# The recurrence layer's first sequence, begun inside the gated experts' last two sequences

## The chip, the cores and the metric

One Trainium2 chip, one of its cores. The metric is the device time of one execution in microseconds; lower is better. The kernel before took 852.6 us (median of 3 runs, 851.83 to 853.53).

## What is computed

Four layers over x of 8 sequences x 512 tokens x 128 channels, each as x = x + layernorm(layer(layernorm(x))): block attention, gated experts (8 experts, 2 taken, and a shared one), a recurrence layer with its own two norms and a feed-forward part, and ReLU experts (15, 3 taken). The change lies between the second and the third:

```python
def _L0_ffn_ref(x, router, experts_gate, ...):
    coef = ...                                  # top 2 of a softmax over 8
    gate, up = x @ experts_gate, x @ experts_up
    return sum(coef * ((silu(gate) * up) @ experts_down)) + shared_out

def wkv(w, u, k, v):                            # over tokens
    w = -exp(w)
    p = maximum(pp, u + k);  e1 = exp(pp - p);   e2 = exp(u + k - p)
    y = (e1 * aa + e2 * v) / (e1 * bb + e2)
    p2 = maximum(pp + w, k); e1b = exp(pp + w - p2); e2b = exp(k - p2)
    aa, bb, pp = e1b * aa + e2b * v, e1b * bb + e2b, p2

def _L1_attn_ref(x, ...):
    xn = layer_norm(x, ln1_g, ln1_b); xx = token_shift(xn)
    k, v, sr = mixed(xn, xx) @ Wk, ... @ Wv, sigmoid(... @ Wr)
    x = x + (sr * wkv(time_decay, time_first, k, v)) @ Wo
    ...                                         # second norm, feed-forward
```

Since x goes through a norm ahead of the layer and through the layer's own norm, the kernel takes two norms in a row before the keys.

## The kernel before

Each layer is a stage with one function per engine (`sync`, `gpsimd`, `scalar`, `tensor`, `vector`); every engine runs its functions of the four stages one after the other, in the order in which they are written, and semaphores are the only tie between engines. So the order within each engine's queue is written by hand. A tile of work is one sequence b (0 to 7) of 512 tokens, as 4 tiles of 128 tokens or as 128 channels x 512 tokens.

*Gated experts* (`swiglu_experts_layer`, L993 on). Per sequence 5 steps i: step 0 is the shared expert, 1 to 4 are pairs of experts. In each step TensorE makes gate and up (`gate_and_up`, six 128x512 products, L908 to L910), ScalarE the tanh (L1099), VectorE the product (`hide`, L1206 and L1216), GpSimd weighs it by the coefficients (`weigh`, L1057), and TensorE adds it two steps later through `down` (L1167). Between the steps each engine's `body` does the router of the next sequence (softmax, top 2; its coefficients go through DRAM by SyncE, `keep` and the spread of L1041), the norm on the way out of the sequence before (`out_moments`, `norm_out.take_power`, `out_apply`, `add`), and in the last sequence, b = 7, the start of the recurrence's own work for sequence 0: `take_power(0)` and `second_power(0)` on GpSimd, `second_variance(0)` and `take_moments(1)` on VectorE, `apply_x(0)`, `scale_xs(0)` and `move_xT(0)` on ScalarE, and the transposes `move_x(0)` on TensorE into bank 0. Bank 0 is the router's bank as long as there is a next sequence; bank 7 is unused in this stage.

*Recurrence* (`rwkv_layer`, L1763 on). Ahead of its loop stands a head, written out by hand. VectorE: five memsets, decay, `second_variance(1)`, scan of the maxima (`scan_top`, L2110), `subtract_top` (L2115), two clips (L2120), then `recurrence(0)` (denominators L2125, v products L2128, numerators L2130, now-products L2133), the experts' last moments, the moments of sequence 2, `output(0)` (reciprocal L2137, product L2140, gate L2144), `moments_1(0)`. ScalarE: exp of the decay, `apply_x(1)`, `scale_xs(1)`, two distances (L1932), four exps (L1937), tanh of r. GpSimd: `second_power(1)`, `past(0,0)`, `past(0,1)` (L1868 and L1873), then the experts' last power and sum. TensorE: keys of sequence 0 (`project_k`, L2017 and L2018), values and r, the experts' last `down` products (L1196), transposes and keys of sequence 1, and the projection of the output of sequence 0 (`project_x1`, L2034), which waits for VectorE's gate. Then eight bodies, all of one pattern.

## Time and profile before

| | |
|---|---|
| median of 3 runs | 852.6 us |
| lowest, highest | 851.83, 853.53 us |
| the profiled execution: time | 849.89 us |
| its span in the profile | 848.2 us |
| TensorE (PE) busy | 699.9 us, 83% |
| VectorE (DVE) busy | 674.8 us, 80% |
| ScalarE (ACT) busy | 471.7 us, 56% |
| GpSimd (POOL) busy | 460.6 us, 54% |
| granted TensorE clock, mean | 0.929 |

The profile is of one execution; its times are counted from the start of its span. The gated experts run until about 416 us, the recurrence from there to about 630. A row of a timeline gives start, duration, engine, line, operation, and what it writes and reads; in brackets stands the idle time of the engine before it and what ended it. A row of the windows gives start and end, length, then the busy time and number of instructions of PE, PEld (weight loads), DVE, ACT and POOL, the granted clock, the busy share of the DMA engines and GB/s. The granted clock is 1.00 for the 2.4 GHz level and 0.50 for 1.2 GHz.

### The profile page before, as it was taken

How to read it: one execution, taken by the hardware profiler on the slowest of the kernel's cores; microseconds unless marked ns; L12 is line 12 of the kernel's file. 1: busy time of each engine (PE TensorE's matmuls, PEld its weight loads, DVE VectorE, ACT ScalarE, POOL GpSimd, SP SyncE). 2: the span in 40 equal slices, each digit the busy share in tenths (PEclk: the TensorE clock that was granted, in tenths of full speed). 3: DMA queues.
4: the chain of work that ended last, by engine and by line, in shares of the span. 5: the costliest groups of instructions: out<-in, count | busy, mean ns of one | idle time of the engine just before them, and what ended most of it. 6: DMA issues, size and time to landing. Idle time of an engine off the chain costs nothing.

```text
span 848.2 us, 16110 instructions
## 1 busy us (share of the span) xinstructions
PE 699.9 (83%) x5728; PEld 522.5 (62%) x5728; DVE 674.8 (80%) x1807; ACT 471.7 (56%) x938; POOL 460.6 (54%) x485
## 2 busy tenths in 40 slices
PE   3878899879777788888848897887469999999996
PEld 1456677656656667777525565554457778777774
DVE  5547787866784797888788989998858998989876
ACT  4434655545455345444626667765366667776674
POOL 7524565545475366565654454553445565665554
PEclk9679999999997889999979989998789999999998
DMA  5423532382100112111100000000034345435350
GB/s 149 94 41 74 112 63 55 83 166 62 31 5 5 48 51 82 71 52 63 39 1 0 1 1 1 1 0 1 0 127 161 126 163 200 133 134 194 141 200 25
DMA packets 42288, 62.73 MB, mean 74 GB/s; under 512 B 8088, under 2 KB 33832, under 8 KB 39136
## 3 DMA queue, kind: packets, MB, share of 16 engines
q1 hardware_dynamic: 31088, 57.69, 23.0%
q10 hardware_dynamic: 11120, 4.03, 2.4%
q8 instruction: 45, 0.74, 0.4%
q14 instruction: 35, 0.29, 0.1%
HBM read 46.24 MB, written 2.47 MB: 57 GB/s over the span
## 4 chain that ended last, share of the span: by engine, by line
PE 34%; DVE 25%; POOL 13%; issue 11%; DMA 7%; ACT 7%; SPq 2%; ACTq 0%; POOLq 0%; DVEq 0%
DMA at_q_rows<-at_max_partsT 6%; PE bank L1511 6%; POOL re_weighed_low L1374 4%; PE bank L908 3%; PE bank L910 2%; PE bank L909 2%; PE bank L540 2%; DVE sw_gated L1206 2%; PE bank L2048 2%; PE bank L556 2%; PE bank L509 2%; PE bank L514 2%; SPq L256 2%; PE bank L489 2%; DVE sw_hidden L1216 2%
## 5 line engine op out<-in xcount | busy, mean ns | idle before, releaser
L297 POOL TENSOR_SCALAR_AFFINE_SELECT at_probs<-at_probs 128x512 f32<-128x512 f32 x128 | 81.1, 636 | 112.3 <-ACT at_probs L405 111.4
L649 DVE TENSOR_REDUCE at_neg_max<-bank 128x4 f32<-128x512 f32 x128 | 85.8, 685 | 59.7 <-PE bank L514 58.4
L1374 POOL TENSOR_TENSOR re_weighed_low<-re_weighed,re_weighed_high 128x512 fp32r<-128x512 f32 x63 | 85.0, 1349 | 84.0 <-ACT re_weighed_high L1440 73.9
L405 ACT ACTIVATE at_probs<-bank 128x512 f32<-128x512 f32 x128 | 75.9, 595 | 89.9 <-PE bank L540 87.9
L1594 DVE SCALAR_TENSOR_TENSOR re_weighed<-bank,b,re_coefs 128x512 f32<-128x512 f32 x120 | 87.7, 743 | 15.8 <-PE bank L910 13.4
L1440 ACT ACTIVATE re_weighed_high<-re_weighed 128x512 fp32r<-128x512 f32 x128 | 77.6, 627 | 18.9 <-DVE re_weighed L1594 9.0
L1435 ACT ACTIVATE re_weighed<-re_weighed 128x512 f32<-128x512 f32 x64 | 40.3, 629 | 46.7 <-DVE re_weighed L1594 46.7
L1057 POOL TENSOR_TENSOR sw_weighed<-sw_hidden,sw_coefs 128x512 f32<-128x512 f32 x32 | 41.2, 1287 | 45.0 <-DVE sw_hidden L1216 44.8
L540 PE MATMUL bank<-at_q_rows,at_k_rows 128*128 128x128 bf16 x512 | 51.0, 226 | 15.2 <-DMA at_q_rows<-at_max_partsT 13.2
L1370 DVE SCALAR_TENSOR_TENSOR re_weighed_low<-re_weighed,re_weighed_high 128x512 fp32r<-128x512 f32 x64 | 61.2, 956 | 0.0
L509 PE MATMUL bank<-at_mask,ident_bf 128*128 128x512 bf16 x128 | 51.9, 406 | 10.4 <-DVE at_neg_max L649 10.4
L908 PE MATMUL bank<-rer_x_high,high_w 128*128 128x512 f32 x128 | 57.1, 446 | 0.0
L1511 PE MATMUL bank<-re_weighed_high,re_high_w 128*128 128x512 f32 x127 | 50.8, 400 | 5.5 <-DVE re_weighed_low L1370 5.4
L514 PEld LDWEIGHTS bank<-at_k_rows,at_q_rows 96*128 96x128 bf16 x512 | 42.1, 102 | 17.9 <-issue 4.3
L514 PE MATMUL bank<-at_k_rows,at_q_rows 96*128 96x128 bf16 x512 | 52.7, 228 | 0.0
L540 PEld LDWEIGHTS bank<-at_q_rows,at_k_rows 128*128 128x128 bf16 x512 | 33.5, 100 | 29.2 <-DMA at_q_rows<-at_max_partsT 14.9
L910 PE MATMUL bank<-rer_x_low,high_w 128*128 128x512 f32 x128 | 50.9, 397 | 0.0
L909 PE MATMUL bank<-rer_x_high,low_w 128*128 128x512 f32 x128 | 50.7, 396 | 0.0
L1511 PE MATMUL bank<-re_weighed_high,re_low_w 128*128 128x512 f32 x127 | 50.3, 396 | 0.0
L1511 PE MATMUL bank<-re_weighed_low,re_high_w 128*128 128x512 f32 x127 | 50.1, 394 | 0.0
L1099 ACT ACTIVATE sw_tanh_gate<-bank 128x512 f32<-128x512 f32 x40 | 24.0, 603 | 43.2 <-PE bank L910 42.8
L556 PE MATMUL bank<-at_probs,at_v_wide 128*32 128x128 f32 x1024 | 43.4, 290 | 4.4 <-POOL at_probs L297 4.4
(314 smaller groups left out, 1973.5 us busy)
## 6 DMA issues: line engine op xcount, KB each, us to landing
re_coefs<-rer_coefs_kept SPq DMA_DIRECT2D x24, 1280.0 KB, 6.9
sw_coefs<-swr_coefs_kept SPq DMA_DIRECT2D x64, 128.0 KB, 2.9
at_q_rows<-at_q SPq DMA_DIRECT2D x42, 128.0 KB
at_k_rows<-at_k SPq DMA_DIRECT2D x42, 128.0 KB
w<-in_L_ffn_eW ACTq DMA_DIRECT2D x2, 960.0 KB
out<-x_tokens SPq DMA_DIRECT2D x7, 256.0 KB, 2.5
at_q_rows<-at_q SPq DMA_DIRECT2D x12, 64.0 KB
at_k_rows<-at_k SPq DMA_DIRECT2D x12, 64.0 KB
```

The lines of the kernel that those rows point to most:

```text
L297: pool.affine_select(out=slot, in_=slot, compare_op=ALU.is_ge, fill=0.0, base=0, pattern=[[0, GROUP], [1, P]], channel_multiplier=-1)\
L405: act.activation(probs[:, n % PROBS, :], key_bank[u % 2][:, :], ACT.Exp, scale=SCALE)\
L509: pe.matmul(bank[:, :], ident_bf[:, :], mask[:, :].rearrange("p (a k) -> p a k", a=1).to_broadcast([P, GROUP, P]), start=True, stop=False, ...
L514: mm = pe.matmul(tile_of(bank, j), q_rows[p][0:MAX_ROW, h, t * P:(t + 1) * P], k_rows[p][0:MAX_ROW, h, t * P:(t + 1) * P], start=False, st ...
L540: mm = pe.matmul(tile_of(key_bank[u % 2], j), k_rows[p][:, h, t * P:(t + 1) * P], q_rows[p][:, h, t * P:(t + 1) * P], start=True, stop=True)
L649: dve.tensor_reduce(neg_max[:, t, g * GROUP:(g + 1) * GROUP], score_bank[u % 2][:, :].rearrange("p (j k) -> p j k", k=P), AX.X, ALU.max, n ...
L908: pe.matmul(out, high, self.x_high[p][:, :], start=True, stop=False)
L910: return pe.matmul(out, high, self.x_low[p][:, :], start=False, stop=True)
L1374: low = engine.tensor_tensor(weighed_low[:, s, :], weighed[:, i % HIDDEN, :], weighed_high[:, s, :].bitcast(FP32), ALU.subtract)
L1440: act.activation(weighed_high[:, i % PARTS, :], weighed[:, i % HIDDEN, :], ACT.Relu).then_inc(high_done, 1)
L1511: mm = pe.matmul(sum_bank[p][:, :], weight["w2"][:, i, :], h[:, s, :], start=False, stop=(i == STEPS - 1 and j == 2), skip_group_check=True)
L1594: dve.scalar_tensor_tensor(out=u, in0=z, scalar=w["b1"][:, i:i + 1], in1=coef_slots[slot][:, (i - 1) % GROUP, :], op0=ALU.add, op1=ALU.mult)\
```

## The change

Parts of the recurrence's work for sequences 0 and 1 move from b = 7 to b = 6 of the experts, and from the recurrence's head to b = 7. No operation is added or dropped; bank 7 takes sequence 0's transposes in place of bank 0. The helpers (`past`, `distance`, `exponent`, `project_k`, `scan_top`, `subtract_top`, `clip`, `scan_denom`) keep their bodies and move out of the engine functions.

- VectorE: moments of sequence 0 from b = 6 to b = 5 (step 4), those of sequence 1 from b = 7 step 1 to b = 6 step 4; second variance of sequence 0 to b = 6 step 0. In b = 7: decay and maxima after step 1, second variance of sequence 1, difference and clips after step 2, denominators after step 4. In the head, `output(0)` goes ahead of the moments of sequence 2.
- ScalarE: apply, scaling and transposed copy of sequence 0 to b = 6. In b = 7: exp of the decay after tanh 0, apply of sequence 1 after tanh 2, distances and two exps after tanh 3, two exps after tanh 4.
- GpSimd: powers of sequence 0 to the start of b = 6; second power of sequence 1 behind its first power in b = 7, between weighings 2 and 3; `past(0,0)` after weighing 4, ahead of `add(6)`.
- TensorE: transposes of sequence 0 to b = 6 step 3; keys of sequence 0 to b = 7 step 0. In the head, values stand before the last `down` products and r behind them.

```diff
@@ gated experts, gpsimd
         def body(b, p):
-            last = b == SEQS - 1
-            if last:
+            last, before_last = b == SEQS - 1, b == SEQS - 2
+            if before_last:
                 next_front.norm.take_power(pool, 0)
                 next_front.second_power(pool, 0, first=True)
             weigh(b, 1)
...
             weigh(b, 2)
             if last:
                 next_front.norm.take_power(pool, 1)
+                next_front.second_power(pool, 1)
...
             weigh(b, 4)
+            if last:
+                next_stage().first_past(pool)
             if b >= 1:
                 add(b - 1)
@@ gated experts, scalar
-                if last and i == 2:
+                if before_last and i == 2:
                     next_front.apply_x(act, 0)
                     next_front.scale_xs(act, 0, first=True)
+                if before_last and i == 3:
+                    act.wait_ge(next_front.weights_loaded, next_front.weights_count)
+                    next_front.move_xT(act, 0, banks[7])
+                if last and i == 0:
+                    next_stage().first_decay(act)
+                if last and i == 2:
+                    next_front.apply_x(act, 1)
                 if last and i == 3:
-                    act.wait_ge(next_front.weights_loaded, next_front.weights_count)
-                    next_front.move_xT(act, 0)
+                    next_stage().first_distances(act)
+                if last and i == 4:
+                    next_stage().first_exponents(act)
                 if not first and i == 4:
                     out_apply(b - 1, 1 - p, b == 1)
@@ gated experts, tensor
-                if last and i == 3:
-                    next_front.move_x(pe, 0)
+                if before_last and i == 3:
+                    next_front.move_x(pe, 0, banks[7])
+                if last and i == 0:
+                    next_stage().first_k(pe)
@@ gated experts, vector
-                if last and i == 0:
+                if before_last and i == 0:
                     next_front.second_variance(dve, 0)
+                if before_last and i == 3:
+                    next_stage().first_fill(dve)
+                if before_last and i == 4:
+                    next_front.take_moments(dve, 1)
+                if b == SEQS - 3 and i == 4:
+                    next_front.take_moments(dve, 0)
                 if last and i == 1:
-                    next_front.take_moments(dve, 1)
-                if b == SEQS - 2 and i == 4:
-                    next_front.take_moments(dve, 0)
+                    next_stage().first_top(dve)
+                if last and i == 2:
+                    next_front.second_variance(dve, 1)
+                    next_stage().first_diff(dve)
+                if last and i == 4:
+                    next_stage().first_denom(dve)
@@ recurrence, gpsimd
-        first.second_power(pool, 1)
-        past(0, 0)
-        past(0, 1)
+        past(pool, 0, 1)
         before.last_power(pool)
         before.last_add(pool)
@@ recurrence, scalar
-        act.wait_ge(weights_loaded, weights_count)
-        act.activation(exp_decay[:, :], w["decay"][:, :], ACT.Exp).then_inc(decay_done, 1)
-        first.apply_x(act, 1)
         first.scale_xs(act, 1)
-        act.wait_ge(decay_done, 3)
-        distance(0, 0)
-        distance(0, 1)
-        for n in range(4):
-            exponent(0, n)
         gate_r(0)
@@ recurrence, tensor
-        project_k(0)
         pe.wait_ge(before.hidden_done, before.hiddens)
-        project_vr(0)
+        project(pe, 0, "wv", v_bank)
         before.last_down(pe)
+        project(pe, 0, "wr", r_bank)
         first.move_x(pe, 1)
@@ recurrence, vector
+    def first_diff(dve):
+        subtract_top(dve, 0)
+        clip(dve, 0, 0)
+        clip(dve, 0, 1)
...
-        dve.wait_ge(first.rstd_2_done, 1)
-        first.second_variance(dve, 1)
-        dve.wait_ge(decay_done, 2)
-        scan_top(0)
-        subtract_top(0)
-        for n in range(2):
-            clip(0, n)
+        dve.memset(xn2T[:, 0:1], 0.0).then_inc(filled, 1)
         recurrence(0)
         before.last_moments(dve)
+        output(0)
         first.take_moments(dve, 2)
-        output(0)
         moments_1(0)
```

## Rows read from the trace of the kernel before

**Rows 1.** Windows over experts' last sequence, head, and two short stretches at half clock

```profile
399.10:413.40 14.30, 12.98 (x74) 10.61 (x74) 12.02 (x47) 7.76 (x18) 11.26 (x13) 1.00 0.25 75
415.80:436.80 21.00, 11.26 (x36) 5.78 (x36) 16.65 (x37) 10.48 (x25) 13.12 (x12) 0.77 0.00 1
...
437.00:440.50 3.50, 3.50 (x11) 2.47 (x12) 1.47 (x5) 0.00 (x0) 0.19 (x1) 0.50 0.00 0
490.00:495.00 5.00, 5.00 (x19) 3.97 (x18) 4.79 (x18) 3.34 (x7) 1.46 (x2) 0.50 0.00 0
```

**Rows 2.** Timeline of VectorE over the head

```profile
415.08 0.69 DVE L1216 SCALAR_TENSOR_TENSOR sw_hidden<-sw_gated,bank 128x512 f32<-128x512 f32 x1
...
417.62 0.15 DVE L2222 TENSOR_SCALAR rk_decay<-rk_exp_decay 128x1 f32<-128x1 f32 x1 [1.81 <-ACT rk_exp_decay L2000]
...
423.89 1.23 DVE L2125 TENSOR_TENSOR_SCAN rk_denom<-rk_exps 128x512 f32<-128x512 f32 x1 [1.81 <-ACT rk_exps L1937]
...
425.73 1.88 DVE L2130 TENSOR_TENSOR_SCAN rk_numer<-rk_exps,rk_enter_v 128x512 f32<-128x512 f32 x1
...
431.38 3.34 DVE L2137 RECIPROCAL rk_sum_inv<-rk_sum 128x512 f32<-128x512 f32 x1
434.75 1.28 DVE L2140 TENSOR_TENSOR rk_wkv<-rk_sum_v,rk_sum_inv 128x512 f32<-128x512 f32 x1
...
438.99 0.69 DVE L2152 SCALAR_TENSOR_TENSOR rk_x<-bank,rf_xs 128x512 f32<-128x512 f32 x1 [2.23 <-PE bank L2034]
```

**Rows 3.** Timeline of TensorE over the head

```profile
416.14 1.26 PE L2017 MATMUL bank<-rf_xnT,share_wk 128*128 128x512 f32 x2 [2.77 <-DVE rk_denom L2219]
...
418.90 1.75 PE L2017 MATMUL bank<-rf_xnT,share_wv 128*128 128x512 f32 x2
...
421.35 1.02 PE L2017 MATMUL bank<-rf_xnT,share_wr 128*128 128x512 f32 x2
...
423.06 1.95 PE L1196 MATMUL bank<-down,sw_weighed 128*128 128x128 f32 x16
...
436.81 0.58 PE L2034 MATMUL bank<-rwkv_wo,rk_gated 128*128 128x128 f32 x1 [8.45 <-DVE rk_gated L2144]
```

**Rows 4.** Timeline of VectorE in the experts' last two sequences

```profile
388.57 0.69 DVE L1206 SCALAR_TENSOR_TENSOR sw_gated<-sw_tanh_gate,bank 128x512 f32<-128x512 f32 x1 [2.18 <-ACT sw_tanh_gate L1099]
...
397.65 0.68 DVE L1206 SCALAR_TENSOR_TENSOR sw_gated<-sw_tanh_gate,bank 128x512 f32<-128x512 f32 x1
...
405.87 0.16 DVE L1722 TENSOR_TENSOR rf_var<-rf_norm_rstd 128x4 f32<-128x4 f32 x1 [0.43 <-POOL rf_norm_rstd L118]
...
407.67 0.86 DVE L67 BATCH_NORM_STATS2 rf_norm_stats<-x_tokens 128x6 f32<-128x128 f32 x4
...
409.14 0.67 DVE L1206 SCALAR_TENSOR_TENSOR sw_gated<-sw_tanh_gate,bank 128x512 f32<-128x512 f32 x1
...
411.22 0.69 DVE L1206 SCALAR_TENSOR_TENSOR sw_gated<-sw_tanh_gate,bank 128x512 f32<-128x512 f32 x1 [0.69 <-ACT sw_tanh_gate L1099]
```

**Rows 5.** Timeline of GpSimd, experts and head

```profile
388.12 1.27 POOL L1049 TENSOR_TENSOR x_tokens<-x_tokens,sw_yn 128x512 f32<-128x512 f32 x1 [0.37 <-DMA sw_coefs<-swr_coefs_kept]
...
411.86 1.01 POOL L118 TENSOR_TENSOR rf_norm_rstd<-rf_norm_var_eps,minus_half 128x4 f32<-128x4 f32 x1
...
426.61 2.06 POOL L1873 TENSOR_TENSOR rk_sum<-rk_past,rk_exps 128x512 f32<-128x512 f32 x1
```

**Rows 6.** Timeline of ScalarE, experts' last sequence and head

```profile
407.70 1.64 ACT L127 ACTIVATE rf_xs<-x_tokens,rf_norm_shift,rf_norm_rstd 128x128 f32<-128x128 f32 x4
409.43 1.28 ACT L1748 ACTIVATE rf_xhat<-rf_xs,rf_rstd 128x128 f32<-128x128 f32 x4
...
422.73 2.17 ACT L1937 ACTIVATE rk_exps<-rk_args 128x512 f32<-128x512 f32 x4
```

**Rows 7.** Timeline of SyncE's queue

```profile
400.49 4.92 SPq L1041 DMA_DIRECT2D sw_coefs<-swr_coefs_kept  x8
```

**Rows 8.** The page's DMA issues: size, median us to landing

```profile
sw_coefs<-swr_coefs_kept SPq DMA_DIRECT2D x64, 128.0 KB, 2.9
```

More of the change, by code:

```diff
@@ L1108, in body @@
         def body(b, p):
-            first, last = b == 0, b == SEQS - 1
+            first, before_last, last = b == 0, b == SEQS - 2, b == SEQS - 1
             for i in range(STEPS):
@@ L1171, in body @@
         def body(b, p):
-            first, last = b == 0, b == SEQS - 1
+            first, before_last, last = b == 0, b == SEQS - 2, b == SEQS - 1
             for i in range(STEPS):
@@ L1856, in tiles, with past, first_past @@
         return ap.rearrange("p (t c) -> p t c", t=TILES)
+    def past(pool, b, n):
+        entered, passed, total = ((denom, past_1, sum_1), (numer, past_v, sum_v))[n]
+        pool.wait_ge(exps_done, 4 * b + 4)
+        pool.wait_ge(scans, 3 * b + 1 + 2 * n)
+        pool.tensor_tensor(passed[:, :], exps[:, 2, :], entered[:, 0:TOK], ALU.mult)\
+            .then_inc(past_done, 1)
+        if n == 1:
+            pool.wait_ge(now_v_done, b + 1)
+        pool.wait_ge(past_done, 2 * b + n + 1)
+        pool.tensor_tensor(total[:, :], passed[:, :], (exps[:, 3, :], now_v[:, :])[n], ALU.add)\
+            .then_inc(sums_done, 1)
+    def first_past(pool):
+        past(pool, 0, 0)
     def sync(sp):
@@ L1889, in body @@
             if after >= 1:
-                past(b + 1, 1)
+                past(pool, b + 1, 1)
             if b >= 2:
@@ L1923, in last_apply, with distance, exponent, first_decay @@
         norm_3.apply(act, SEQS - 1, lambda t: yn[:, t, :], lambda t: out3[(SEQS - 1) % 2][:, t, :])
+    def distance(act, b, n):
+        act.wait_ge(diff_done, b + 1)
+        act.activation(args[:, 2 + n, :], diff[:, :], ACT.Relu, scale=(1.0, -1.0)[n],
+                       bias=(w["first"], minus_first)[n][:, :]).then_inc(apart_done, 1)
+    def exponent(act, b, n):
+        act.wait_ge((args_done, apart_done)[n // 2], 2 * b + n % 2 + 1)
+        act.activation(exps[:, n, :], args[:, n, :], ACT.Exp, scale=(-1.0, 1.0, -1.0, -1.0)[n])\
+           .then_inc(exps_done, 1)
+    def first_decay(act):
+        act.wait_ge(weights_loaded, weights_count)
+        act.activation(exp_decay[:, :], w["decay"][:, :], ACT.Exp).then_inc(decay_done, 1)
+    def first_distances(act):
+        act.wait_ge(decay_done, 3)
+        distance(act, 0, 0)
+        distance(act, 0, 1)
+        exponent(act, 0, 0)
+        exponent(act, 0, 1)
+    def first_exponents(act):
+        exponent(act, 0, 2)
+        exponent(act, 0, 3)
     def scalar(act):
@@ new lines, in first_fill, with first_top @@
+    def first_fill(dve):
+        for col, value in ((xnT, 0.0), (top, START), (numer, 0.0), (denom, 0.0)):
+            dve.memset(col[:, 0:1], value).then_inc(filled, 1)
+    def first_top(dve):
+        dve.wait_ge(filled, 4)
+        dve.wait_ge(decay_done, 1)
+        dve.tensor_scalar(decay[:, :], exp_decay[:, :], -1.0, None, ALU.mult).then_inc(decay_done, 1)
+        dve.wait_ge(weights_loaded, weights_count)
+        dve.tensor_scalar(minus_first[:, :], w["first"][:, :], -1.0, None, ALU.mult).then_inc(decay_done, 1)
+        dve.wait_ge(decay_done, 2)
+        scan_top(dve, 0)
```

134 lines of the change are left out of this document (62 added, 72 removed).

## The prediction

> **What bounds the kernel now.** I read the windows first. In the gated experts' last sequence (sequence 7, 399.1 to 413.4) TensorE is busy 12.98 of 14.30 us and VectorE 12.02; in the stretch to the recurrence's first output projection (415.8 to 436.8) VectorE has 16.65 of 21.00 us and TensorE only 11.26, at a mean clock of 0.77 [rows 1]. So experts are bound by several engines at once, and the recurrence's head by VectorE and what it waits for. Then the timeline of VectorE over that head [rows 2]: the last hidden part of the experts starts at 415.08 and ends at 415.77; after it VectorE idles 1.81 (exp of the decay, behind ScalarE's queue), does the second variance of sequence 1, the maxima, difference and clips (418.1 to 422.1), idles 1.81 for the exps, does denominators, v products and numerators, the experts' moments, the moments of sequence 2 and the 3.34 us reciprocal, the product and the gate, which end at 436.77. TensorE waited 8.45 us for exactly that gate before the projection at 436.81 [rows 3]. So the head is 436.77 - 415.77 = 21.0 us of one VectorE queue, and all recurrence bodies start behind it.
>
> **The change, part by part.** I walk the queues in time, in the old trace's clock.
>
> Sequence 5, VectorE: the moments of sequence 0 (price as those of sequence 1 now: stats at 407.67, next work at 409.14, so 1.47 us [rows 4]) come in before sequence 6's first product. There VectorE was idle 2.18 us waiting for tanh [rows 4], so: nothing. Without that cover it would be 1.5 us.
>
> Sequence 6, GpSimd: the power of norm 0 starts when the sum of x ends (388.12 + 1.27 = 389.4 [rows 5]), its rstd is there at 390.4; the same step in sequence 7 kept VectorE idle 0.43 and took 0.48 (405.87 to 406.35 [rows 4]). VectorE is otherwise free at 389.98, so it goes on at 390.9 instead of 390.03: +0.9, and VectorE has no idle time left from there to 402, so it is paid. ScalarE gets the apply and the scaling of sequence 0 (4 x-tile activations each, 1.64 and 1.28 [rows 6]) before tanh 3: the queue gets there behind the router's exponents, by about 394, so xs to 395.6, scaling to 396.9, tanh to 397.4. Its reader, the product at 397.65 [rows 4], is itself at 398.6 by then: 1.1 us of cover. The transposes into bank 7 hold TensorE from 395.0 to 397.4; gate 4 ends at 398.8, tanh 4 at 399.4, its reader is at 401.4: cover 2. Coefficients of sequence 7 are moved at 400.6 rather than 399.0, so SyncE's spread, whose eight issues took 4.92 us from 400.49 on [rows 7] and land 2.9 after issue [rows 8], shifts by 1.6; the first slot (two issues of 0.6, then 2.9) is there by about 406.2 and the first weighing of sequence 7 is at 407.8: cover 1.6.
>
> Sequence 7, step 0: the key projection is queued on TensorE behind the down product. At full clock such a pair costs 1.71 (421.35 to 423.06 [rows 3]). Gate 0 at 400.05, down to 402.3, k to 404.0, gate 1 to 405.5; VectorE reads its tanh at 406.4: cover 0.4, and only because VectorE and ScalarE are 0.9 late too. It costs 1.4 if that cover is gone. The second variance of sequence 0 is away from here, which returns the 0.9 of sequence 6. Step 1: moments out (1.47), two column operations and the scan of the maxima in (1.2 and about 0.2, from the 1.23 of a scan and the 0.15 of the decay [rows 2]). Product 2 thus starts at 409.2 against 409.14: +0.1 so far.
>
> Step 2 is where the change pays. VectorE now waits for rstd of sequence 1. GpSimd makes it behind the weighing of step 2, which itself waits for VectorE's hidden 2 (410.6): weighing 410.6 to 411.9, power to 412.9, as now [rows 5]. VectorE, in order, stands from 410.6 to 413.0 (2.4), second variance to 413.5, difference and clips to 415.1. Queued behind it: product 3, and through it weighing 3, gate and moments. ScalarE's apply of sequence 1 waits for the shift at 413.15 and takes 1.64, then tanh 3 to 415.3. Product 3 starts at 415.3 where it started at 411.22: +4.1. Experts' moments 1.8, product 4 at 418.6, ends at 420.0 (tanh 4 ends at 418.3, behind two distances and two exps of 0.54 to 0.65 each on ScalarE [rows 6], just in time): **+4.25** against 415.77.
>
> The head after that: denominators 1.2, to 421.2. TensorE, idle since 413.4 (416.14 less 2.77 [rows 3]), starts v at 420.05. A pair was 1.71 at full clock and 2.76 (416.14 to 418.90) after 2.77 us idle; two passes at the clock 0.50 seen in 437 to 440.5 [rows 1] are 3.4. Idle is 6.7 us here, nearer to the 8.45 us case whose clock was 0.50, so I take 3.4 (bounds 1.7 and 3.4): v at 423.45. This covers up to 2.2 us of the denominators' trouble with GpSimd, whose last weighing runs beside them. Then v products 0.7, numerators (1.23 undisturbed, as the denominators' 1.23, or 1.88 beside GpSimd's sum [rows 2]; I take 1.88 since the sum of x runs then) to 426.0, now-products 0.65, last moments 1.8 to 428.4, reciprocal 3.35, product 1.3 (half of that, 0.69, undisturbed), gate 0.7: 433.75. The moments of sequence 2, 1.47 like those above, move behind the gate into the 2.23 us that VectorE waited for the projection [rows 2], free. The head is 13.75 us instead of 21.0: **-7.25**. What then could be late: the key projection of sequence 1, ahead of the output projection on TensorE (done by about 430.3), and the sum of x for sequence 7, which must be in before VectorE's add at 436.0 (GpSimd's power ends 429.9, apply 431.4, sum 432.7). Both have 3 us.
>
> Sum: +4.25 - 7.25 = **-3.0 us**. The profiled execution is 849.89 us (span 848.2), so 846.9; the median of the three runs is 852.6, 2.7 above it, so the forecast is 852.6 - 3.0 = **849.6**. Bounds: v at full clock and ports free give -6.0 (below). GpSimd's 2.06 beside 1.27 [rows 5] says 0.8 is lost per clash; one more clash on the path costs 0.8.
>
> Rules weighed against this. The stretch at 0.50 is the 1.2 GHz level and followed an idle stretch of 8.45 us [rows 1, 3]. The Trainium skill (TensorE: Matmul & The Clock Gate, "What's actually happening") says that the throttled state is the default and activity releases it; by it v is at half from its first pass, -3.0, whereas the 2.76 row would give -3.6. Beside GpSimd's operations two-input VectorE operations grew from 1.23 to 1.88 [rows 2]. The Trainium skill (SBUF — State Buffer, "Who interferes with whom") says that the later of two such operations is blocked for the whole of the other; by it the numerators and the product would pay 1.26 each, 1.3 more than I count, so -1.7 (a rival below).
>
> **Rivals.**
> *More is won.* The clock is up when v comes, or numerators and product meet no GpSimd work: v at 421.8, then 0.7 + 1.23 + 0.65 + 1.8, reciprocal at 426.1, gate ends about 430.8: -6.0, 846.6. For: after 2.77 us idle the first pair took 2.76, not 3.4 [rows 3]. Against: the idle is longer now.
> *The clock falls in sequence 6.* TensorE stands about 2 us for the new transposes. If it drops to 0.50 for 4 us, gate 4 takes 2.8 instead of 1.4, gate 0, k and gate 1 follow late: gate 1's tanh at 408 instead of 406, +1.6: -1.4, 851.2. Against: TensorE stood 1.3 of 14.3 us in sequence 7 and the clock was 1.00 throughout [rows 1].
> *The key projection of sequence 1 binds.* If TensorE stays at half from v on (last down 3.5, r 3.4, transposes 1, ScalarE 0.8, k 3.4) it reaches the output projection at 435.6 instead of 433.75: -1.2, 851.4.
> *Every clash with GpSimd blocks in full.* The numerators and the product wait out a whole GpSimd operation, 1.26 each, where rows show 0.65 and 0.6 of it: -1.7, 850.9. The section of the Trainium skill on who interferes with whom asks for this. Against: 1.88 is only half of such an operation over 1.23 [rows 2].
> *Slower: the clock stays down through sequence 7.* Place: TensorE in the experts' last sequence, where it has 13 us of work plus 1.7 of keys in 14.3 and cannot catch up. Each microsecond at 0.50 costs 0.5 once its 0.4 cover is gone. From some 6 us on the gain is nil within measurement, from about 9.5 us on (4.7 lost) it is a measurable loss; twelve would be +3, about 855. For: the clock was 0.50 through 490 to 495 with TensorE busy all of it [rows 1], so a stretch at half can go on under work. Against: there is no stretch under 1.00 in sequence 7 now.
> That the change doesn't do what it says would be a TensorE that waits for the keys' inputs in step 0; they are ready at 398.2, two microseconds ahead, so I give it nothing apart.
>
> **How the numbers follow.** Forecast (-1.8 to -4.8) 0.50; more is won 0.13; clock in sequence 6 0.11; keys of sequence 1 bind 0.07; full blocks 0.05; slower 0.14. A measurement of this kernel tells some 0.2% (1.7 us) from no change. Faster 0.63, same 0.23, slower 0.14. The range goes from just under the gain rival, 846.4, to past the two middle rivals and a little of the slow one, 853.3.
>
> **What would show it.** In the changed kernel's profile: VectorE idle about 2.4 us in the last sequence before the second variance, released by GpSimd's power; product 3 some 4 us later; no idle for decay and exps in the head; v products waiting about 2 us for TensorE; TensorE's idle before the output projection 3 to 4 us instead of 8.45; the gate's end 3 us earlier. Wrong would be: no idle at the second variance, a clock under 1.00 between 395 and 413, or recurrence bodies that give back the 3 us by another clock pattern.

## The result and the profile after

| | before | after |
|---|---|---|
| median of 9 runs each, same chip | 851.83 us (849.03 to 856.29) | 846.56 us (842.4 to 847.83) |
| ratio after to before, 95% interval | | 0.9931 (0.9909 to 0.9953) |
| profiled execution: time, span | 849.89, 848.2 us | 846.56, 844.8 us |

The change makes the kernel 0.69% faster, some 5.9 us by the ratio (4.0 to 7.8 by its interval). The forecast was 3.0 us: the right sign, and half the size. The page of the changed kernel, its head and part 1:

```profile
span 844.8 us, 16110 instructions
...
PE 702.7 (83%) x5728; PEld 523.6 (62%) x5728; DVE 670.6 (79%) x1807; ACT 471.8 (56%) x938; POOL 460.7 (55%) x485
```

The instructions are as many as before. The executions of one kernel scatter by some 5 us, so a single span can't carry a difference of 3 us. A stretch inside the profile can: the gated experts' sequences 2 to 6 keep a period of 16.8 us (16.74 to 16.80) in every profile, and I count from VectorE's step-0 product of sequence 5 in each. This product is called the mark below. In the kernel before that product is

```profile
372.52 0.69 DVE L1216 SCALAR_TENSOR_TENSOR sw_weighed<-sw_gated,bank 128x512 f32<-128x512 f32 x1
```

and in the changed kernel the first row of the next fence. Its timeline of VectorE, the lines that answer to [rows 2] and [rows 4] (start, duration, engine, line, operation, tiles, idle before and what ended it):

```profile
372.41 0.69 DVE L1234 SCALAR_TENSOR_TENSOR sw_weighed<-sw_gated,bank 128x512 f32<-128x512 f32 x1
...
390.33 0.16 DVE L1749 TENSOR_TENSOR rf_var<-rf_norm_rstd 128x4 f32<-128x4 f32 x1 [0.46 <-POOL rf_norm_rstd L118]
...
412.56 0.16 DVE L1749 TENSOR_TENSOR rf_var<-rf_norm_rstd 128x4 f32<-128x4 f32 x1 [2.36 <-POOL rf_norm_rstd L118]
...
415.00 0.69 DVE L1224 SCALAR_TENSOR_TENSOR sw_gated<-sw_tanh_gate,bank 128x512 f32<-128x512 f32 x1 [0.37 <-ACT sw_tanh_gate L1107]
...
418.52 0.69 DVE L1234 SCALAR_TENSOR_TENSOR sw_hidden<-sw_gated,bank 128x512 f32<-128x512 f32 x1
419.13 1.22 DVE L2163 TENSOR_TENSOR_SCAN rk_denom<-rk_exps 128x512 f32<-128x512 f32 x1
...
423.08 0.69 DVE L2192 TENSOR_TENSOR rk_enter_v<-rk_exps,bank 128x512 f32<-128x512 f32 x1 [2.73 <-PE bank L2054]
423.80 1.26 DVE L2194 TENSOR_TENSOR_SCAN rk_numer<-rk_exps,rk_enter_v 128x512 f32<-128x512 f32 x1
...
426.00 0.89 DVE L67 BATCH_NORM_STATS2 sw_norm_out_stats<-bank 128x6 f32<-128x128 f32 x4 [0.36 <-PE bank L1214]
...
427.48 3.35 DVE L2201 RECIPROCAL rk_sum_inv<-rk_sum 128x512 f32<-128x512 f32 x1
430.86 0.69 DVE L2204 TENSOR_TENSOR rk_wkv<-rk_sum_v,rk_sum_inv 128x512 f32<-128x512 f32 x1
431.59 0.69 DVE L2208 SCALAR_TENSOR_TENSOR rk_gated<-rk_tanh_r,rk_wkv 128x512 f32<-128x512 f32 x1
```

The new waits are there: 0.46 us before the second variance of sequence 0 (the 0.43 of [rows 4], one sequence earlier) and 2.36 us before that of sequence 1, released by GpSimd's power. The experts' last hidden part ends at 419.21, which is 46.80 after the mark; before it was 415.77, 43.25 after the mark: 3.55 later. The two idles of 1.81 in the head are gone; VectorE waits 2.73 for the values and 0.36 for the down products instead, and the gate ends at 432.28, 59.87 after the mark, where it was 64.24: 4.37 earlier.

TensorE of the changed kernel, against [rows 3]:

```profile
419.26 2.07 PE L2053 MATMUL bank<-rf_xnT,share_wv 128*128 128x512 f32 x2 [5.90 <-DVE sw_hidden L1234]
421.13 1.92 PE L2054 MATMUL bank<-rf_xnT,share_wv 128*128 128x512 f32 x2
422.83 3.12 PE L1214 MATMUL bank<-down,sw_weighed 128*128 128x128 f32 x16
...
430.06 1.02 PE L2054 MATMUL bank<-rf_xnT,share_wk 128*128 128x512 f32 x2
432.43 1.13 PE L2076 MATMUL bank<-rwkv_wo,rk_gated 128*128 128x128 f32 x8 [1.35 <-DVE rk_gated L2208]
...
439.88 2.05 PE L2090 MATMUL bank<-share_wr_ffn,rk_xn2T 128*128 128x128 f32 x16 [1.38 <-ACT rk_xn2T L1987]
```

and the windows over the head (columns as in [rows 1]):

```profile
418.80:432.30 13.50, 10.81 (x32) 6.21 (x32) 10.24 (x20) 5.44 (x14) 11.42 (x11) 0.76 0.00 0
419.00:422.80 3.80, 3.54 (x4) 1.51 (x5) 1.35 (x3) 2.66 (x8) 3.63 (x4) 0.50 0.00 0
432.40:440.00 7.60, 5.78 (x21) 3.00 (x22) 7.17 (x29) 2.97 (x7) 3.23 (x4) 1.00 0.01 2
```

The values of sequence 0, behind 5.90 us of idle time, run at the 0.50 clock (419.26 to 422.83, 3.57 us). The output projection, though, comes after 1.35 us of idle time instead of 8.45, and runs in 1.13 us instead of 2.07; values and r of sequence 1 behind it run at full clock as well (432.4 to 440.0 at 1.00). The gate projection of sequence 0 starts at 439.88, 67.47 after the mark. Before it was here, 73.72 after the mark:

```profile
446.24 2.52 PE L2048 MATMUL bank<-share_wr_ffn,rk_xn2T 128*128 128x128 f32 x16 [2.41 <-ACT rk_xn2T L1942]
```

So the head has won 6.25 us at this point: 4.37 up to the gate's end, 1.88 between the gate's end and the gate projection (7.60 us instead of 9.48). TensorE's clock acts on that second stretch through ScalarE: the copy `rk_xn2T`, for which the gate projection waits, stands in ScalarE's queue behind the tanh of r of sequence 1, and this tanh waits for TensorE's last r pass. Before and after:

```profile
443.39 0.60 ACT L1928 ACTIVATE rk_tanh_r<-bank 128x512 f32<-128x512 f32 x1 [9.24 <-PE bank L2018]
```

```profile
437.03 0.60 ACT L1983 ACTIVATE rk_tanh_r<-bank 128x512 f32<-128x512 f32 x1 [5.42 <-PE bank L2054]
```

In the kernel before this tanh starts 6.63 us behind the gate's end, in the changed one 4.75 us; the difference is the 1.88.

The last gate projection of the stage is 229.20 after the mark, before it was 235.37: 6.17, all still there (two later profiles of the changed kernel give 227.79 and 229.24). Behind it this one execution gave 2.9 us back: the last feed-forward's products fell into a stretch at half clock. The chain of waits there, after (start, us, what):

```profile
607.25 1.03 PE bank L935 x4
608.28 5.00 PE bank L2102 x6
```

and before:

```profile
613.53 0.61 PE bank L935 x4
614.14 2.67 PE bank L2060 x6
```

### The profile page after: what moved, and what is told of

It reads as the page before. It is cut to its first block, busy times and chain, and to the rows that moved or that the text cites. A ratio compares the mean times of both kernels' runs of the same rounds, so it can differ in the third digit from the quotient of the medians.

```text
span 844.8 us, 16110 instructions
## 1 busy us (share of the span) xinstructions
PE 702.7 (83%) x5728; PEld 523.6 (62%) x5728; DVE 670.6 (79%) x1807; ACT 471.8 (56%) x938; POOL 460.7 (55%) x485
## 3 DMA queue, kind: packets, MB, share of 16 engines
HBM read 46.24 MB, written 2.47 MB: 58 GB/s over the span
## 4 chain that ended last, share of the span: by engine, by line
PE 30%; DVE 27%; POOL 14%; issue 12%; DMA 8%; ACT 6%; SPq 3%; POOLq 0%; DVEq 0%; ACTq 0%
PE bank L1538 6%; DMA at_q_rows<-at_max_partsT 5%; POOL re_weighed_low L1401 4%; DVE sw_gated L1224 2%; PE bank L908 2%; PE bank L540 2%; PE bank L910 2%; PE bank L909 2%; PE bank L556 2%; SPq L256 2%; PE bank L489 2%; DMA at_k_rows<-at_k 2%; DVE sw_hidden L1234 1%; PE bank L514 1%; PE bank L509 1%
```

## The experiments

All times from one profile each are given from the same mark: the gate's end, the start of the gate projection of sequence 0 ("head"), TensorE's idle time before the output projection, and that projection's duration. The ratio is that of the timed runs to the kernel before, on one chip per batch.

| kernel | gate's end | head | idle, projection | ratio (95%) |
|---|---|---|---|---|
| before | 64.24 | 73.72 | 8.45, 2.07 | 1 |
| changed | 59.87 | 67.47 | 1.35, 1.13 | 0.9931 (0.9909 to 0.9953) |
| changed, second batch | 59.80 | 67.40 | 1.35, 1.13 | 0.9935 (0.9916 to 0.9953) |
| changed, fourth batch | 59.88 | 67.48 | 1.35, 1.13 | 0.9929 (0.9903 to 0.9956) |
| moves only | 62.57 | 72.89 | 4.90, 2.05 | 1.0015 (1.0003 to 1.0028) |
| orders only | 62.25 | 72.58 | 6.40, 2.08 | 0.9981 (0.9966 to 0.9996) |
| changed, moments of sequence 2 first | 61.83 | 70.79 | 4.13, 2.04 | 0.9978 (0.9965 to 0.9990) |
| changed, r first | 62.40 | 71.67 | 4.00, 1.71 | 0.9979 (0.9964 to 0.9995) |
| before, idle filled | 64.32 | 71.86 | 0.98, 1.16 | 0.9994 (0.9979 to 1.0010) |
| changed, power early | 57.95 | 65.55 | 1.34, 1.13 | 0.9931 (0.9916 to 0.9945) |
| changed, idle before values filled | 58.39 | 67.55 | 2.80, 2.04 | 0.9947 (0.9928 to 0.9967) |
| power early, both idles filled | 56.59 | 64.62 | 0.99, 1.16 | 0.9927 (0.9902 to 0.9953) |

**The changed kernel with the moments of sequence 2 ahead of the reciprocal again.** Is VectorE's queue the path?

```diff
         before.last_moments(dve)
+        first.take_moments(dve, 2)
         output(0)
-        first.take_moments(dve, 2)
         moments_1(0)
```

> The changed kernel with one order of VectorE's head undone: the moments of sequence 2 stand ahead of the reciprocal again. Theory A (VectorE's head is the path, and TensorE's idle time ahead of the first output projection sets the clock of what follows): the gate's end moves 1.5 us later, TensorE's idle before the projection grows from 1.35 to about 2.8, the whole is 1.5 us slower than the changed kernel if the clock holds (ratio to before 0.995) and up to 3.4 slower if it falls to 0.50 again. Theory B (the gain is made by TensorE's part alone, VectorE has slack): the same time as the changed kernel, ratio 0.993.

```profile
434.82 2.04 PE L2076 MATMUL bank<-rwkv_wo,rk_gated 128*128 128x128 f32 x8 [4.13 <-DVE rk_gated L2208]
...
443.63 3.06 PE L2090 MATMUL bank<-share_wr_ffn,rk_xn2T 128*128 128x128 f32 x16 [1.82 <-ACT rk_xn2T L1987]
```

The gate ends 1.96 us later (the 1.5 of the moments, and the product takes 1.28 instead of 0.69), TensorE has stood 4.13 us, the projection runs at half, and the head is 3.32 longer. The ratio is 0.0047 above the changed kernel's, 4.0 us. VectorE's queue is the path, and the 1.96 us there drew another 1.36 us behind it: theory A, at the dear end of what it allowed (3.4 us; 3.32 in the head, 4.0 by the times). Theory B falls.

**The kernel before with TensorE's idle filled.** What is the clock alone worth?

```diff
         pe.wait_ge(diff_done, 1)
         project_k(1)
+        for _ in range(9):
+            pe.matmul(x1_bank[:, :], shares["wk"][0][:, :], xnT[:, 1:1 + TOK], start=True, stop=True)
         project_x1(0)
```

> The kernel before, with nine throwaway passes of 128x512 into the output projection's own bank, queued on TensorE between the keys of sequence 1 and the output projection, where it stood idle for 8.45 us; no result changes. Theory A: the output projection and the values and r of sequence 1 run at the full clock (the projection 1.0 instead of 2.07 us, values 1.7 instead of 2.6), the gate projection of sequence 0 starts about 1.9 us earlier, the whole 1.9 faster than before, ratio 0.998; VectorE's gate ends where it did, at 436.8. Theory B: most of the change's gain is the clock, so ratio 0.994 or 0.995.

```profile
426.91 7.89 PE L2101 MATMUL bank<-rf_xnT,share_wk 128*128 128x512 f32 x18
435.78 1.16 PE L2034 MATMUL bank<-rwkv_wo,rk_gated 128*128 128x128 f32 x8 [0.98 <-DVE rk_gated L2146]
...
443.26 2.05 PE L2048 MATMUL bank<-share_wr_ffn,rk_xn2T 128*128 128x128 f32 x16 [1.38 <-ACT rk_xn2T L1942]
```

The gate ends where it did (64.32), the projection takes 1.16, and the gate projection starts 1.86 us earlier: the 1.9 that theory A named, and the same 1.88 that the change won behind the gate. In the timed runs the 1.9 us can't be told from nothing: 0.9994 (0.9979 to 1.0010) contains both 0.998 and no gain, but not theory B's 0.995. The clock is a part of the gain, not the gain.

**The changed kernel with GpSimd's first power of sequence 1 early.** Is the 2.36 us stall on the path?

```diff
         def body(b, p):
...
+            if last:
+                next_front.norm.take_power(pool, 1)
             weigh(b, 1)
...
             weigh(b, 2)
             if last:
-                next_front.norm.take_power(pool, 1)
                 next_front.second_power(pool, 1)
```

> The changed kernel with one move: GpSimd's first power of sequence 1 stands at the start of the experts' last sequence, ahead of weighing 1, and no longer behind weighing 2. Theory A: VectorE's 2.36 us of waiting before the second variance is gone and ScalarE applies sequence 1 from about 408.5, product 3 starts at about 412 instead of 415.0, all of the head follows 2.5 to 3 us earlier, ratio to before about 0.990. Theory C (the stall is covered, since VectorE waits 2.73 us for the values later): within 0.5 us of the changed kernel.

```profile
412.03 0.69 DVE L1235 SCALAR_TENSOR_TENSOR sw_hidden<-sw_gated,bank 128x512 f32<-128x512 f32 x1
412.64 0.15 DVE L1750 TENSOR_TENSOR rf_var<-rf_norm_rstd 128x4 f32<-128x4 f32 x1
...
416.44 0.69 DVE L1235 SCALAR_TENSOR_TENSOR sw_hidden<-sw_gated,bank 128x512 f32<-128x512 f32 x1
```

The second variance follows the hidden part at once, and the next hidden part starts 4.41 us after its predecessor instead of 6.21. The head is 1.9 us shorter than the changed kernel's (65.55), less than the 2.5 to 3 expected: behind the stall the variance now meets GpSimd's weighing (one of its three small operations takes 1.27 us, started 0.02 us after a weighing of 1.28 us and ended with it). Against theory C the stall was on the path in the profile; in the times of this batch, 0.9931, nothing of it shows. It was run again below.

**The changed kernel with TensorE's idle before the values filled.** What do slow values cost?

```diff
+        for _ in range(7):
+            pe.matmul(first.bank[:, :], shares["wk"][0][:, :], xnT[:, 1:1 + TOK], start=True, stop=True)
         pe.wait_ge(before.hidden_done, before.hiddens)
         project(pe, 0, "wv", v_bank)
```

> The changed kernel with seven throwaway passes of 128x512 on TensorE ahead of the values of sequence 0, into bank 0, where it stood idle for 5.9 us; no result changes. Theory A: values take 1.7 instead of 3.6 us, VectorE's wait of 2.73 us for them shrinks to about 0.9, the gate ends 1.8 us earlier and the whole is 1.8 us faster than the changed kernel, ratio to before about 0.991. Theory C (the values are not on the path, GpSimd's sums are): the same as the changed kernel.

```profile
420.74 1.12 PE L2053 MATMUL bank<-rf_xnT,share_wv 128*128 128x512 f32 x2
...
432.43 2.04 PE L2076 MATMUL bank<-rwkv_wo,rk_gated 128*128 128x128 f32 x8 [2.80 <-DVE rk_gated L2210]
```

Values now take 1.8 us and the gate ends 1.5 us earlier (the numerators, earlier too, now start behind GpSimd's product `rk_past` and take 1.71 instead of 1.26). But the keys of sequence 1 are finished earlier too, so TensorE stands 2.80 us instead of 1.35 before the projection, the projection is at half clock again, and the head is 67.55, as if nothing had been done. Both theories missed: the values are on the path, and what they win is lost one wait later.

**The changed kernel with r ahead of the down products again.**

```diff
         project(pe, 0, "wv", v_bank)
+        project(pe, 0, "wr", r_bank)
         before.last_down(pe)
-        project(pe, 0, "wr", r_bank)
         first.move_x(pe, 1)
```

> The changed kernel with TensorE's order in the head undone: r of sequence 0 stands ahead of the experts' last down products again. Theory A: the down products end 1.7 us later at full clock, up to 3.4 at half; VectorE's last moments waited 0.36 us for them already, so they and the gate come 1.7 to 2 us later, the whole 1.7 to 2 slower than the changed kernel. Theory D (the order on TensorE is worth nothing, since r must be done anyway): the same time.

VectorE and TensorE of this kernel:

```profile
427.43 0.89 DVE L67 BATCH_NORM_STATS2 sw_norm_out_stats<-bank 128x6 f32<-128x128 f32 x4 [2.05 <-PE bank L1214]
...
432.30 1.57 DVE L2204 TENSOR_TENSOR rk_wkv<-rk_sum_v,rk_sum_inv 128x512 f32<-128x512 f32 x1
```

```profile
434.75 1.71 PE L2076 MATMUL bank<-rwkv_wo,rk_gated 128*128 128x128 f32 x8 [4.00 <-DVE rk_gated L2208]
```

The last moments wait 2.05 us for the down products instead of 0.36, the product clashes with GpSimd's sum of x (1.57), the gate ends 2.5 later, TensorE has stood 4.00, the clock is down: head 4.2 longer, ratio 0.0044 to 0.0048 above the changed kernel's. Theory A in kind, dearer than its 1.7 to 2 by the clash and the clock.

The edits so far came in batches of their own, and are compared with the changed kernel by their ratios to the kernel before. Beside the r-first kernel the changed kernel itself was taken along once more.

> The changed kernel itself once more, beside the three others of this batch. Theory A: ratio to before 0.993 as in the first comparison, the gate projection of sequence 0 starts 67.5 us after the step-0 product of sequence 5 (73.7 in the kernel before), and what its end differs from that comes from the clock after it. If the clock happened to help the first comparison, the ratio is nearer to 0.996.

It gave 0.9935 (0.9916 to 0.9953) and a head of 67.40, within 0.1 us of the first profile's.

**Moves alone and orders alone.** The change has two parts: the moves into the experts' last two sequences, and two orders in the head. Moves only is the changed kernel with both edits above at once; orders only is the kernel before with

```diff
         project_k(0)
         pe.wait_ge(before.hidden_done, before.hiddens)
-        project_vr(0)
+        project(0, "wv", v_bank)
         before.last_down(pe)
+        project(0, "wr", r_bank)
         first.move_x(pe, 1)
...
         before.last_moments(dve)
+        output(0)
         first.take_moments(dve, 2)
-        output(0)
```

> The changed kernel with both orders of the head undone at once (moments of sequence 2 ahead of the reciprocal, r of sequence 0 ahead of the last down products): the moves into the experts' last two sequences alone. Theory A (the moves and the orders add up, each worth its own microseconds): the gate ends about 63.5 to 64 us after the step-0 product of sequence 5, where it ended at 64.2 in the kernel before, at 59.9 in the changed one, at 61.8 and 62.4 with one order undone; TensorE's idle before the output projection is back at 4 us or more, so it runs at half clock; ratio to before 0.999 to 1.001: the moves alone win nothing. Theory E (the moves are what wins, the orders are trimmings): ratio 0.995 or 0.996.

> The kernel before with the two orders alone: the reciprocal of sequence 0 ahead of the moments of sequence 2, r of sequence 0 behind the experts' last down products. Theory A: the moments of sequence 2 (1.5 us) go into VectorE's wait for the projection, TensorE's idle before it falls from 8.45 to about 7, so the clock is at half there as before; 1.5 us from gate to gate, ratio 0.998. The down products weren't waited for in the kernel before, so their order gives nothing. Theory F (the orders alone are what wins): 0.995 or less.

Moves only, VectorE and TensorE:

```profile
427.02 0.89 DVE L67 BATCH_NORM_STATS2 sw_norm_out_stats<-bank 128x6 f32<-128x128 f32 x4 [1.32 <-PE bank L1214]
```

```profile
435.24 2.05 PE L2076 MATMUL bank<-rwkv_wo,rk_gated 128*128 128x128 f32 x8 [4.90 <-DVE rk_gated L2208]
```

Orders only, TensorE:

```profile
434.05 2.08 PE L2034 MATMUL bank<-rwkv_wo,rk_gated 128*128 128x128 f32 x8 [6.40 <-DVE rk_gated L2145]
```

Moves alone win nothing, they lose 0.15% (interval 1.0003 to 1.0028). Orders alone win 0.19%. Apart they shorten the head by 0.83 and 1.14 us, together by 6.25. Up to the gate's end the two are nearly additive (1.67 and 1.99 against 4.37). Of the 1.99 of the orders alone 1.5 are the moments, as expected, and 0.6 a product that no longer meets GpSimd's sum of x (0.69 instead of 1.28). Behind the gate they aren't additive: alone, each leaves TensorE idle for 4.9 or 6.4 us, the projection at half clock, and 10.3 us from the gate's end to the gate projection, even more than the 9.48 of the kernel before, since the half clock lasts longer behind it (the second passes of the values of sequence 1 take 1.91 and 1.92 us instead of 1.25); together the idle is 1.35, and it is 7.60. So of the 4.3 us that the pair wins beyond its parts 3.6 lie behind the gate, in the clock. What theory A said of each part alone held (idle, half clock, 0.998 for the orders; the moves came out at its 1.001 or a little above, and their gate ended 1 us earlier than it guessed). That the two add up, as it also said, did not: the ratios of the parts leave next to nothing together, and the pair gives 0.69%.

**Fills against the clock further on.** Three kernels asked whether the clock is worth more elsewhere. The first is the changed kernel with two throwaway passes at the end of each of the recurrence's six first bodies:

```diff
             if after >= 2:
                 project_vr(b + 2)
+                for _ in range(2):
+                    pe.matmul(first.bank[:, :], shares["wk"][0][:, :], xnT[:, 1:1 + TOK], start=True, stop=True)
```

> The changed kernel with two throwaway passes of 128x512 at the end of each of the six first bodies of the recurrence, where TensorE waits 1.4 to 1.8 us for VectorE's normalised rows; bank 0 is free there; no result changes. Theory A (the recurrence's bodies run at half clock in part, because of TensorE's waits, and that is where earlier or later starts win or lose): gate projections at 2.05 instead of 3.78 us, mean clock in the bodies from 0.88 to near 1, 1 to 2 us saved per body, ratio to before 0.980 to 0.990. If the fall of the clock doesn't hang on these waits: the passes only lengthen TensorE's queue, ratio 0.993 or above.

Windows (columns as in [rows 1]) and a gate projection:

```profile
510.00:520.00 10.00, 8.48 (x50) 5.90 (x49) 9.03 (x8) 6.79 (x15) 7.66 (x6) 1.00 0.00 1
...
560.00:570.00 10.00, 8.47 (x29) 4.16 (x28) 9.17 (x28) 3.91 (x10) 4.46 (x4) 1.00 0.00 1
```

```profile
504.72 2.05 PE L2090 MATMUL bank<-share_wr_ffn,rk_xn2T 128*128 128x128 f32 x16 [0.87 <-ACT rk_xn2T L1987]
```

The clock is at 1.00 from 450 to 570 and gate projections take 2.05 us instead of up to 3.78, yet from the first to the last of them it is 160.3 us, against 161.7, 160.4 and 161.8 in the three profiles of the changed kernel, and the ratio is 0.9944 (0.9921 to 0.9967). This expectation missed: with the clock up the third, fourth and fifth body take 22.84 us each, where the three profiles of the changed kernel have 22.83 to 23.55 in the same places: at most 0.7 us a body, not 1 to 2. VectorE is busy 9.0 to 9.8 us of every 10 in that stretch. So the bodies seem to hang on VectorE, and a slow TensorE mostly hides behind it there; this is read from the busy times, no run tested it further.

The second fills the 5.7 us idle ahead of the last body with six passes into the keys' bank:

```diff
         body(SEQS - 2, after=1)
+        for _ in range(6):
+            pe.matmul(k_bank[:, :], shares["wk"][0][:, :], xnT[:, 1:1 + TOK], start=True, stop=True)
         body(SEQS - 1, after=0)
```

> The changed kernel with only the six throwaway passes ahead of the recurrence's last body; no result changes. Theory A (the changed kernel's profile ended 3.4 us earlier and not the head's 6.25 because the last body fell wholly into a stretch at half clock): the last gate projection takes 2.05 instead of 3.78 us and the last feed-forward's six first passes 2.7 instead of 5.0; ratio 0.990 to 0.991 instead of 0.993. If that stretch is not on the path: 0.993.

```profile
607.18 1.03 PE bank L935 x4
608.21 3.77 PE bank L2102 x6
```

The last gate projection takes 2.05, the six passes 3.77 instead of 5.00, and the time is 0.9953 (0.9935 to 0.9970), not better than the changed kernel. The early power with the fills of the head and this late fill:

> The version with the early power and the two fills of the head, and six more throwaway passes into the keys' bank ahead of the recurrence's last body, where TensorE stands for 5.7 us; no result changes. If the clock in the last body is worth what the profiles say (the last feed-forward took 5.0 us at half against 2.7, the gate projection 3.8 against 2.1), 2 to 4 us less than without the last fill: ratio 0.989 or 0.990. If the time there hangs on VectorE, 0.992 to 0.993 as without it.

0.9933 (0.9918 to 0.9948) with a head of 64.59: the late fill is worth nothing that can be measured.

**The version with the shortest head.** Power early, four passes ahead of the values, two ahead of the output projection:

```diff
+        for _ in range(4):
+            pe.matmul(first.bank[:, :], shares["wk"][0][:, :], xnT[:, 1:1 + TOK], start=True, stop=True)
         pe.wait_ge(before.hidden_done, before.hiddens)
         project(pe, 0, "wv", v_bank)
...
         pe.wait_ge(filled, 5)
+        for _ in range(2):
+            pe.matmul(x1_bank[:, :], shares["wk"][0][:, :], xnT[:, 1:1 + TOK], start=True, stop=True)
         project_x1(0)
```

> The version with the power of sequence 1 early, and TensorE's idle filled in two places: four throwaway passes ahead of the values of sequence 0, two ahead of the output projection; no result changes. Theory A: from the step-0 product of sequence 5 to the gate projection of sequence 0 65.5 us with the early power alone, 1.5 to 1.8 less with the values at the full clock and the projection kept at it, so about 64; ratio to before 0.989. If filling costs on the path what the clock gives, 65.5 and 0.992.

```profile
430.01 1.16 PE L2077 MATMUL bank<-rwkv_wo,rk_gated 128*128 128x128 f32 x8 [0.99 <-DVE rk_gated L2213]
```

Head 64.62 us, 9.1 under the kernel before, close to the 64 expected; ratio 0.9927 where 0.989 was. Because head and time didn't agree, this version, the one with the early power alone and the changed kernel ran again side by side:

> The version with the early power and the two fills of the head once more, beside the changed kernel. Its stretch from the step-0 product of sequence 5 to the gate projection of sequence 0 was 64.6 us, 2.8 less than the changed kernel's, yet its time was 0.9927 of before against 0.9931 and 0.9935. If the head's microseconds reach the end: 2 to 3 us under the changed kernel of this batch, ratio 0.990. If something behind the head takes them back: within 1 us of it again, ratio 0.993, and the profile shows the stretch from the last gate projection to the end, or the bodies, longer by as much.

> The version with the early power alone once more. Head 65.6 us, 1.9 less than the changed kernel. If it reaches the end: ratio 0.991; if not: 0.993.

> The changed kernel a third time, as the measure for the two others: ratio 0.993, head 67.4 us.

| | head | ratio (95%) |
|---|---|---|
| power early and fills | 64.59 | 0.9902 (0.9877 to 0.9928) |
| power early | 65.50 | 0.9913 (0.9885 to 0.9941) |
| changed | 67.48 | 0.9929 (0.9903 to 0.9956) |

The heads repeat within 0.1 us. (The two kernels with fills in the bodies and ahead of the last one have the changed kernel's head, and show 67.33 and 67.36.) The times rank as the heads do, 843.8, 844.6 and 845.2 us in the median of all 12, 12 and 21 runs, which stand in different batches. That leaves the version with the shortest head 1.4 us ahead of the changed kernel where its head is 2.8 ahead, and the intervals overlap. At the last gate projection the three profiles of the changed kernel stand at 229.20, 227.79 and 229.24 after the mark, the two of this version at 225.99 and 227.14: 2.2 us of the 2.8 are still there on the mean. No floor is shown, nor that the whole 2.8 arrive. What differs between profiles beside the head is the stretch ahead of the mark (371.4 to 375.0 us over seventeen profiles), the one from the first gate projection to the last (160.3 to 162.7 us), and the one behind it (240.2 to 243.6), with no edit in them except the fills of the bodies and the late one; that scatter is as large as what was asked, so this stays open.

## Why the prediction was wrong in size

- **Where it pays, and the new wait.** Right. Forecast: 2.4 us stall, product 3 4.1 later, the last hidden part 4.25 later. Measured: 2.36, 3.9, and 3.55. Of the last 0.7, 0.3 is a term priced wrong: the experts' moments took 1.48 us from their start to the next product, where the 1.8 of the old trace had a clash with GpSimd in it. Another 0.2 is product 3, which came that much earlier, and the rest is rounding in the sum.
- **Covers in sequences 5 to 7.** Right. The moments of sequence 0 were free, sequence 6 became 0.85 longer (0.9 forecast), transposes, coefficients and keys of sequence 0 cost nothing.
- **The head up to the gate, -7.25.** Measured from 419.21 to 432.28: 13.07 instead of 21.0, -7.93. Values took 3.57 (forecast 3.4, at half clock from the first pass: by the rule that the throttled state is the default and activity releases it (the Trainium skill, TensorE: Matmul & The Clock Gate, "What's actually happening"), the trace agrees: clock 0.50 over 419.00 to 422.80). VectorE's first use of them came 3.87 behind the last hidden part, where the sum had 3.4. Numerators took 1.26 and the product 0.69, where I had taken the clashed 1.88 and 1.3. The last moments took 1.48 as well, not 1.8. The down products made them wait 0.36, which the sum didn't have.
- **The step that failed is the end of the sum.** The prediction stopped at the gate's end, -3.0, and carried everything behind it over unchanged. But the 2.07 us projection and the values behind it in the old trace were slow because TensorE had stood 8.45 us, and the change takes that idle away. I wrote that the idle would be 3 to 4 us and drew no price from it, so the term behind the gate stood at nothing. Two things were wrong in that. The idle was 1.35, since the slow down products ended later and the gate earlier; and it had a price: the stretch from the gate's end to the gate projection fell from 9.48 to 7.60. That is 1.88 us of the 6.25; filling the old idle without any other edit won 1.86 in the same place. With the idle that I forecast there would have been little to win: the two kernels with one order undone stood 4.13 and 4.00 us idle and have 8.96 and 9.27 in this stretch, 0.5 and 0.2 under the old 9.48.
- **The other half of the miss** is 1.37 us before the gate (4.37 against 3.0): some 0.6 from the two sets of experts' moments, 1.2 from the two clashes that didn't happen, 0.2 from product 3, less 0.8 for values and down products.
- **"More is won"** named the size, -6.0, with half of its reason: no clashes, yes; values at full clock, no. That its 846.6 is the median measured is luck: the 1.7 us that its values at full clock would have brought came from the clock behind the gate, which it doesn't name. **The clock falls in sequence 6**: it did fall, to 0.50 from about 384.7 to 387.6, but in step 0 and ahead of the transposes, and no product of VectorE came later by it. **The key projection of sequence 1 binds**: no, it ended 1.3 us ahead of the gate. **Every clash blocks in full**: no, the product (0.69) met no operation of GpSimd and the numerators (1.26) only the last 0.17 us of one; more below. **Slower**: no, TensorE was at 1.00 from 388 to 418.
- Since the clock scatters behind the head, the profiled execution alone (3.4 us less span) would have seemed to confirm the 3.0. The timed runs and the count from the mark show otherwise.

## What to carry to other kernels

When work is moved ahead of a wait, go on with the sum behind the wait: what runs after a long idle on TensorE may have been priced in the old trace at half clock (here 2.07 us for a projection behind 8.45 us of idle), and gets cheaper when that idle shrinks (1.13 us behind 1.35). Two edits that each shorten a queue may be worth little apart, as here (+0.15% and -0.19%), and 0.7% together, here mostly because only both bring TensorE's idle down far enough; so undo a change part by part, and both parts at once, before a part is called idle. To judge a few microseconds in one place, count within the profile from a mark just ahead of it, not by the spans.

## What the runs showed of the hardware that I had not expected

**Which operation pays for a clash is the one that starts second.** In the changed kernel VectorE's numerators started at 423.80 and took 1.26 us; GpSimd's sum, started 0.13 us later, took 2.19 instead of 1.29:

```profile
411.51 1.02 POOL L118 TENSOR_TENSOR rf_norm_rstd<-rf_norm_var_eps,minus_half 128x4 f32<-128x4 f32 x1
...
419.29 2.11 POOL L1062 TENSOR_TENSOR sw_weighed<-sw_hidden,sw_coefs 128x512 f32<-128x512 f32 x1
...
423.93 2.19 POOL L1054 TENSOR_TENSOR x_tokens<-x_tokens,sw_yn 128x512 f32<-128x512 f32 x1
```

In the kernel before GpSimd's product was first,

```profile
425.26 1.26 POOL L1868 TENSOR_TENSOR rk_past<-rk_exps,rk_denom 128x512 f32<-128x512 f32 x1 [4.98 <-DVE rk_denom L2125]
```

it took its 1.26 undisturbed until 426.52, and VectorE's numerators, started at 425.73, ended at 427.61 [rows 2], 1.09 after it (alone such a scan takes 1.22 to 1.26). So the second one waits out the rest of the first, and then runs. The Trainium skill states this as an exclusive lock (SBUF — State Buffer, "Who interferes with whom"), and these rows agree. I had read the 1.88 as "half of a clash" and given every clash a fixed price; the price is about the rest of the other's operation, and here a lead of 0.13 us decided who paid.

**A clock that is gained can be lost at the next wait.** Filling the idle before the values made them 1.8 us faster and lengthened the next idle from 1.35 to 2.80 us, and the projection behind it fell back from 1.13 to 2.04 us. In the second profile of the version with the early power the projection after 2.47 us of idle still took 1.13, and it was the gate projection after it that ran slow, 2.99 instead of 2.05. In the seventeen profiles together the projection took 1.13 or 1.16 us in each of the eleven with 0.98 to 2.47 us of idle ahead of it, and 1.71 to 2.08 in each of the six with 2.80 to 8.45.

**The idle ahead doesn't settle it alone.** The values of sequence 0 in the two profiles of the version with the early power, first and second:

```profile
419.98 2.07 PE L2054 MATMUL bank<-rf_xnT,share_wv 128*128 128x512 f32 x2 [4.07 <-DVE sw_hidden L1235]
```

```profile
417.29 1.22 PE L2054 MATMUL bank<-rf_xnT,share_wv 128*128 128x512 f32 x2 [4.09 <-DVE sw_hidden L1235]
```

The kernel and the idle are the same, yet the first two passes took 2.07 us in one and 1.22 in the other, near the 1.12 of the kernel with that idle filled. The gate ended at 57.95 and 57.90 all the same: in the second profile the numerators started earlier, 0.24 us behind GpSimd's sum `rk_sum`, and took 2.10 us instead of 1.26.
